# Gated delta: the inversion's small products with and without a zero product ahead of each group

## What was changed

The function `clear` and its three calls are taken out. Nothing else is changed: the same small products run in the same order with the same waits, each written with `start=True, stop=True`.

```diff
-                def clear(dst):
-                    nc.tensor.matmul(dst[:, 0:64], core.zero_bf[:, 0:128], core.zero_bf[:, 0:64], start=True, stop=True)
-
                 def solve_y(g, level):
...
                             pe.wait_ge(x_kept[v], g + 1)
                             pe.wait_ge(xt_kept[v], 2 * g + 1)
-                        clear(bank[4 + 2 * v])
                         for b in range(B):
                             for e, o in blocks(m):
...
                         pe.wait_ge(y_kept[v], 2 * g + level + 1)
                         if level == 0:
-                            clear(bank[5 + 2 * v])
                             for b in range(B):
                                 e, o = blocks(m)[0]
...
                             mm.then_inc(u_made[v], 1)
-                        clear(bank[4 + 2 * v])
                         for b in range(B):
```

## What the kernel has to compute

```python
def step(Sm, inp):
    q_t, k_t, v_t, b_t, a_t = inp
    Sm = Sm * a_t[..., None, None]
    kv = jnp.einsum('bhk,bhkv->bhv', k_t, Sm)
    u = (v_t - kv) * b_t[..., None]
    Sm = Sm + k_t[..., None] * u[:, :, None, :]
    o = jnp.einsum('bhk,bhkv->bhv', q_t, Sm)
    return (Sm, o)
...
ctx, _ = gated_delta_rule(query, key, value, beta, alpha)
ctx = rms_norm(ctx.astype(jnp.float32), rms_w)
...
gate = jax.nn.silu(x @ w_gate.T)
return gate * ctx @ w_out.T
```

## Baseline

| what | value |
| --- | --- |
| time, median of 3 runs | 1749.76 us (1749.41 to 1757.98) |
| the profiled execution's own time | 1746.05 us |
| its span | 1744.3 us |
| TensorE products (PE), busy in the span | 1422.0 us, 82% |
| GpSimd (POOL), busy in the span | 539.9 us, 31% |
| L426 and L421, the substitution on GpSimd | 198.3 us and 176.4 us |
| stretch 193 to 250 us (one iteration) | PE 56.99, VectorE 46.96, GpSimd 51.83 us busy |
| stretch 470 to 532 us (one iteration, no `fill`) | PE 52.81, VectorE 24.52, GpSimd 25.14 us busy |

### Profiler output for the unedited kernel

The page is one execution under the profiler, slowest core; times in us unless marked ns, Lnnn a source line. Parts: engine busy times, 40 slices in busy tenths (PEclk is TensorE's granted clock), DMA queues, the critical chain, the costliest instruction groups (busy, mean ns, idle before and its releaser), DMA issues. The chain is left out here.

```text
span 1744.3 us, 28689 instructions
## 1 busy us (share of the span) xinstructions
PE 1422.0 (82%) x10823; PEld 965.4 (55%) x10823; DVE 1071.5 (61%) x1798; ACT 805.2 (46%) x1764; POOL 539.9 (31%) x720
## 2 busy tenths in 40 slices
PE   6739999999888477879999787999999667777535
PEld 4426777778777233344444565777777534444423
DVE  5777889788432475845552224333333599999866
ACT  3336456654443244552010103334444289999734
POOL 1599999998830531000000000000000123333200
PEclk8868999998987788989999999999999889999867
DMA  3211332133110433013223141010010000000000
GB/s 102 70 34 42 86 86 60 35 72 95 38 37 1 55 42 56 3 62 114 90 85 114 45 149 50 25 35 25 24 36 15 19 1 2 2 2 2 1 0 25
DMA packets 88889, 80.00 MB, mean 46 GB/s; under 512 B 57311, under 2 KB 71775, under 8 KB 88559
## 3 DMA queue, kind: packets, MB, share of 16 engines
q1 hardware_dynamic: 88271, 78.07, 16.8%
q10 hardware_dynamic: 504, 0.41, 0.2%
HBM read 64.43 MB, written 7.47 MB: 41 GB/s over the span
## 5 line engine op out<-in xcount | busy, mean ns | idle before, releaser
L426 POOL TENSOR_TENSOR a_x_blocks<-a_x_blocks,a_xt_blocks 64x31 f32<-64x31 f32 (+15 forms) x248 | 198.3, 800 | 19.4
L421 POOL TENSOR_TENSOR a_xt_blocks<-a_l_blocks,a_x_blocks 64x31 f32<-64x31 f32 (+15 forms) x248 | 176.4, 711 | 62.4 <-DMA a_l_blocks<-delta_blocks 42.5
L2683 POOL MEMSET e_k_own<- 64x1024 bf16 x4 | 3.8, 945 | 550.9 <-POOLq L62 550.7
L2182 PE MATMUL psum<-c_xw,c_w_qkv 128*128 128x512 f32 x384 | 165.3, 593 | 0.0
L2939 DVE TENSOR_REDUCE e_top<-psum 128x1 f32<-128x1024 f32 x128 | 155.9, 1219 | 9.4 <-PE psum L2732 8.5
L2838 ACT ACTIVATE e_e<-psum,e_bias,e_q_scale 128x1024 f32<-128x1024 f32 x128 | 155.2, 1212 | 8.8 <-POOL e_bias L2693 6.0
L2742 PE MATMUL psum<-ident_bf,e_e_big 128*128 128x128 bf16 x1024 | 79.8, 222 | 69.1 <-ACT e_e_t L2843 64.1
L2693 POOL TENSOR_SCALAR e_bias<-e_top,e_q_neg 128x1 f32<-128x1 f32 x128 | 79.7, 623 | 178.7 <-DVE e_top L2939 176.2
L2742 PEld LDWEIGHTS psum<-ident_bf,e_e_big 128*128 128x128 bf16 x1024 | 60.9, 99 | 128.2 <-DVE e_e_big L2945 121.9
L2182 PEld LDWEIGHTS psum<-c_xw,c_w_qkv 128*128 128x128 f32 x384 | 72.8, 190 | 91.2 <-issue 90.9
L2412 PE MATMUL psum<-x_chan,d_w_qkv 128*128 128x512 f32 x256 | 115.0, 592 | 0.0
(11 more groups left out here) (433 smaller groups left out, 3137.0 us busy)
## 6 DMA issues: line engine op xcount, KB each, us to landing
a_alpha<-delta_alpha SPq DMA_DIRECT2D x16, 512.0 KB, 5.2
c_mix<-expert_weights SPq DMA_DIRECT2D x16, 512.0 KB, 3.9
c_aw<-expert_weights SPq DMA_DIRECT2D x16, 512.0 KB, 3.8
c_w_qkv<-in_expert_qkv SPq DMA_DIRECT2D x16, 384.0 KB, 4.4
d_w_qkv<-in_heads_qkvo SPq DMA_DIRECT2D x16, 384.0 KB, 3.1
b_stack<-b_parts SPq DMA_DIRECT2D x90, 64.0 KB
a_w_qk<-in_delta_heads SPq DMA_DIRECT2D x8, 256.0 KB, 3.9
a_w_v<-in_delta_heads SPq DMA_DIRECT2D x8, 256.0 KB, 5.4
```

The costliest lines, as they stand in the source:

```text
L421: gp.tensor_tensor(outer[here, 0:below, 0:j + 1], l_blocks[here, j, j + 1:].unsqueeze(2).broadcast_to([LANES, below, j + 1]), x_blocks[her ...
L426: gp.tensor_tensor(x_blocks[here, j + 1:, 0:j + 1], x_blocks[here, j + 1:, 0:j + 1], outer[here, 0:below, 0:j + 1], ALU.subtract).then_inc ...
L2182: mm = nc.tensor.matmul(bank[2 * kind + half][:], w_slot[p][:, kind, ct, :], xw[p][:, ct, cols(half)], start=False, stop=True, skip_group_ ...
```

## Timing with the edit

New time over old: 0.9955, so close to no change.

| what | before | without the zero products |
| --- | --- | --- |
| time, median of 8 runs | 1749.59 us (1747.01 to 1757.98) | 1742.12 us (1737.58 to 1746.73) |
| ratio | | 0.9955, 95% interval 0.9936 to 0.9974 |
| profiled execution, time and span | 1746.05 and 1744.3 us | 1742.36 and 1740.6 us |
| TensorE starts iteration 0 / 5 / 6 | 131.17 / 415.46 / 467.58 us | 131.34 / 412.61 / 461.16 us |
| first product of the next stage | 572.12 us | 564.56 us |

By the medians the kernel is 7.5 us faster, about 0.4%. In the two traces the gated delta stage alone ends 7.56 us earlier (572.12 - 564.56). The two spans differ by 3.7 us only: some 3 us of the lead are lost in the last two stages, whose code is the same, and the medians do not show that loss.

A forecast was written before the change was run, and what follows sets the result against it. TensorE and GpSimd were taken to run almost level, GpSimd setting the pace in the first five iterations and TensorE alone in front from iteration 6. Gains of 2.2 + 3.6 = 5.8 us gave 1744.0 us, range 1738.5 to 1750.0.

The forecast's parts named there:

- GpSimd soon sets the pace in the first five iterations: Gated delta stage, iterations 0 to 4: 50 zero products cost 6 to 7 us, but only 2.2 us can be gained.
- TensorE needs 56.9 us an iteration and GpSimd 56.4 us, so TensorE slowly falls behind: Gated delta stage, iterations 0 to 5: the two engines run almost level, TensorE 56.9 us an iteration, GpSimd 56.4 us.
- The slack of 2.2 us: TensorE's distance behind GpSimd's copy: 13.2 us in iteration 5, 11.0 us in iteration 0 with a real wait.
- A zero product costs the 0.12 to 0.15 us by which it starts ahead of its group: All 80 zero products: 0.15 us each at the low clock, 0.12 at the high; 10 to 12 us if all count.
- 24 of the last 30 count, the other six hide in waits: 3.6 us: Last three iterations: six of 30 zero products hidden in waits for copies, the other 24 give 24 x 0.15 = 3.6 us.
- The way to slower: a lower clock for longer: TensorE, last three iterations: low clock for longer costs 3 us each, about 1753 us; chance 0.08 of slower by over 0.5%.
- If GpSimd gave way, all 80 would count and the time would be near 1739 us: Gated delta stage: GpSimd's steps shorten when VectorE's work beside it moves, all 80 zero products count, time near 1739 us.

## Looking back

### Why the prediction was right

The forecast was 1744.0 us, within 0.5%, by two terms: 2.2 us from the first five iterations, 3.6 us from the last three. Measured: 1742.12 us, 7.5 us less (ratio 0.9955), inside the forecast range of 1738.5 to 1750.0 us. The main cause of the outcome is this: each of the 80 zero products put the full array between products on tiles of 32 x 32 or 64 x 64, which took 0.20 to 0.29 us of TensorE at the high clock, and GpSimd's substitution then kept the first five iterations from using most of what came free.

- *GpSimd soon sets the pace in the first five iterations.* Right. TensorE's waits for the inverted blocks rose from 3.9 us (once) to 15.9 us (five times), and its distance to GpSimd's copy in iteration 5 fell from 13.2 to 11.4 us. Iteration 5 starts 2.85 us earlier (412.61 against 415.46), of which 1.1 us is GpSimd itself being earlier (401.20 against 402.30 us) and 1.8 us the used-up distance; forecast was 2.2. With four of GpSimd's 31 substitution steps left out, the first five iterations took 276.4 us with the zero products and 261.9 us without them; with the full substitution it was 284.3 and 281.3 us. Removing the zero products there brought 17.75 us by the medians (1736.2 to 1718.45) and 12.9 us in the stage by the traces.
- *TensorE needs 56.9 us an iteration and GpSimd 56.4 us, so TensorE slowly falls behind.* Read too simply. The 56.9 us are a mean with iteration 0 in it, which took 58.6 us (131.17 to 189.80). From iteration 1 to 5 TensorE started 13.2, 13.7, 13.2, 13.7 and 13.2 us behind GpSimd's copy: it kept step with it already in the kernel before. The slack of 2.2 us was the right one to take all the same. (For 50 zero products the forecast wrote 6 to 7 us; at 0.12 to 0.15 us each they are 6 to 7.5. No term hangs on it.)
- *A zero product costs the 0.12 to 0.15 us by which it starts ahead of its group.* This step was mis-sized, by a factor of up to two. That distance leaves out the time behind the group before, in which nothing starts yet, and the overlap that two neighbouring groups have when nothing full-sized stands between them. The level 0 `solve_x` step of iteration 0 fell from 3.01 to 1.85 us with four products less (0.29 each), the level 1 step from 2.40 to 2.00 us with two less (0.20 each). A zero product of the groups' own tile size cost nothing that the time shows: with the shorter substitution the kernel took 1719.49 us with 80 of them and 1718.45 us with none.
- *24 of the last 30 count, the other six hide in waits: 3.6 us.* The sign was right and the size too small: from iteration 5 to the next stage 156.7 us became 152.0, a gain of 4.7 us. It is made up otherwise than forecast. The small products of an iteration, from the first one to the start of the products with the joined inverse, got shorter by 2.95, 2.35 and 2.35 us in iterations 5, 6 and 7, together 7.65 us or 0.26 us for each of the 30, although the waits for the copies of `y_buf` in them rose by some 2 us. But the iterations as a whole got shorter by 3.57, 0.88 and 0.26 us only. With the shorter substitution the last three iterations gained nothing at all (154.2 us with the zero products, 154.7 us without).
- *The way to slower: a lower clock for longer.* It is seen in each of the last three iterations, and it took back some 4 us. The products with the joined inverse of iterations 5 and 6, kernel before:

```profile
430.65 5.35 PE L618 MATMUL psum<-a_rhs,a_xt_inv 128*128 128x128 f32 x32
...
482.59 4.99 PE L618 MATMUL psum<-a_rhs,a_xt_inv 128*128 128x128 f32 x32
```

  and the kernel after:

```profile
424.85 6.40 PE L612 MATMUL psum<-a_rhs,a_xt_inv 128*128 128x128 f32 x32
...
473.82 5.83 PE L612 MATMUL psum<-a_rhs,a_xt_inv 128*128 128x128 f32 x32
```

  The granted clock over these stretches was 0.70 and 0.75 of full speed before, 0.56 and 0.63 after, a loss of 1.05 and 0.84 us. In iteration 7 it is the last 32 output products of the stage, 2.1 us, at a granted clock of 1.00 before and 0.77 after. Kernel before:

```profile
561.95 7.14 PE L658 MATMUL psum<-a_w_out,a_y_buf 128*128 128x256 f32 x32 [1.30 <-ACT a_y_buf L828]
```

  and the kernel after:

```profile
552.31 9.23 PE L652 MATMUL psum<-a_w_out,a_y_buf 128*128 128x256 f32 x32 [1.30 <-ACT a_y_buf L822]
```

  The forecast feared 3 us in each of these iterations, which would have turned the sum; it was less than half of that.
- *If GpSimd gave way, all 80 would count and the time would be near 1739 us.* Too little. With the shorter substitution the kernel already took 1736.2 us with all zero products in, against 1745.8 us for the kernel before on that chip, and 1718.45 us without them. GpSimd cost TensorE more than the distances told, and the 80 products more than 12 us.

The price per product was up to a factor of two too low, and yet the total came out within 2 us. In part that is luck: a larger price changes little in the first five iterations, where another engine sets the pace, but in the last three it was the lower clock and the longer waits for copies that took the surplus, where the sum had six hidden products and no clock. How the 7.5 us split between the first five and the last three iterations stays open within some 2 us. With the products out of the first five alone the kernel took 1746.12 us (ratio 0.9997, 0.9979 to 1.0016), out of the last three alone 1743.35 us (0.9991, 0.9973 to 1.0009), while the traces of these two showed gains of 4.6 and 6.0 us in the stage.

### What to carry to other kernels

Price a product that stands between groups of smaller tiles by the whole step with and without it, from the end of one group to the start of the next, and not by the distance from its own start to the next. If such a product is needed, cut it to the tile size of its neighbours. And before counting a saving of one engine in full, compare how far it runs behind the engine that feeds it, iteration by iteration: the smallest such distance, seen where it really waits, is the floor. Then follow the saving to the end of the iteration: here 2.35 us saved in the small products of iteration 7 were 0.26 us at its end, because later products ran at a lower clock.

### What the runs showed of the hardware that was not expected

Products on different row groups of TensorE overlap across two groups of instructions. The timeline of PE in iteration 0 of the kernel after:

```profile
136.84 0.59 PE L526 MATMUL psum<-a_y_buf,a_xt_inv 32*32 32x32 f32 x13
137.24 0.22 PE L531 MATMUL psum<-a_xt_inv,a_y_buf 32*32 32x32 f32 x2
137.27 0.19 PE L526 MATMUL psum<-a_y_buf,a_xt_inv 32*32 32x32 f32 x1
```

L526 is the first group in the program and L531 the second; two products of the second start 0.03 us before a product of the first. With a full-array zero product between the groups, as in the kernel before, no such row is seen.

A head pair's substitution on GpSimd fell from 56.8 us (345.49 to 402.30) to 46.4 us (402.30 to 448.72) in the kernel before, and from 56.7 to 46.7 us in the kernel after, where VectorE's taps of the convolution for the query and key heads have ended. Groups of GpSimd in the kernel before (count | busy us, mean ns of one | idle), first in 130 to 400 us, then in 405 to 448 us; VectorE is busy for 83% of the first stretch and 61% of the second:

```profile
L426 POOL TENSOR_TENSOR a_x_blocks<-a_x_blocks,a_xt_blocks 64x240 f32<-64x240 f32 x10 | 11.1, 1106 | 0.8
...
L421 POOL TENSOR_TENSOR a_xt_blocks<-a_l_blocks,a_x_blocks 64x240 f32<-64x240 f32 x10 | 10.2, 1019 | 0.8
...
L421 POOL TENSOR_TENSOR a_xt_blocks<-a_l_blocks,a_x_blocks 64x240 f32<-64x240 f32 x2 | 1.5, 754 | 0.2
...
L426 POOL TENSOR_TENSOR a_x_blocks<-a_x_blocks,a_xt_blocks 64x240 f32<-64x240 f32 x2 | 1.4, 691 | 0.2
```

The same operations on the same shape take 1106 and 1019 ns in the mean in the first stretch and 691 and 754 ns in the second. The second has only two of each, and they scatter: in the kernel after they are 1124 and 587 ns. The Trainium skill, "GPSIMD Engine Reference", section "Specifications", says that GpSimd shares its memory interfaces with VectorE and that VectorE instructions with two operands from SBUF contend. The trace agrees in direction: VectorE's taps of the convolution have two such operands, and only those of the value heads are left in the second stretch. No run changed VectorE's work alone, so the cause is not shown.
